# A four-layer graph network on one core: index columns staged two groups ahead, edge attributes loaded one stage earlier

### What is the reference?

```python
def _L0_gnn_ref(source, target, features, hood_coords, Wd1, bd1, g1, b1, Wd2, bd2, g2, b2, W1, W2, W3):
    ...
    d = jax.nn.gelu(layer_norm(x @ Wd1 + bd1, g1, b1), approximate=False)
    d = jax.nn.gelu(layer_norm(d @ Wd2 + bd2, g2, b2), approximate=False)
    w1 = features @ W1
    ...
    logits = w1[target] - w2[source] + d
    ...
x = _layernorm(x + _L0_gnn_ref(src, dst, x, edge_attr_3, ...), axis=-1)
x = _layernorm(x + _L1_gnn_ref(x, ..., edge_index), axis=-1)
x = _layernorm(x + _L2_gnn_ref(x, src, dst, L2_gnn_W, L2_gnn_b), axis=-1)
x = _layernorm(x + _L3_gnn_ref(x, edge_index, ...), axis=-1)
```

### What was edited?

The buffer of the attributes, `attr`, is allocated around the first two stages; its memset and its four loads move from the second stage to the first, and the waits for them with it. The puts and gets take four pairs of staging tiles instead of two: the index column of group g + 2 is copied before the DMAs of group g are issued, and what group g - 2 gathered is copied to `pos` before those of group g. A trip of the loop is four groups, and the first and the last trip are written out.

```diff
         k.s4 = k.dram("s4", (EP, H)); k.d4 = k.dram("d4", (EP, H))
         k.s5 = k.dram("s5", (EP, C)); k.d5 = k.dram("d5", (EP, C))
 
-        index_stage(nc, k, a)
-        mlp_and_gram_stage(nc, k, a)
+        with nc.sbuf_tensor("attr", [P, QUARTER * CE], F32) as k.attr:
+            index_stage(nc, k, a)
+            mlp_and_gram_stage(nc, k, a)
         attention_stage(nc, k, a)
         mean_stage(nc, k)
         batch_norm_stage(nc, k)
...
                     n_loads.append(1)
                 for n, v in enumerate((dstp[1:EP + 1], dstp[2:EP + 2], a["srcp"], dstp[0:EP])):
                     sp.dma_start(ends[:, n, :], v.rearrange("(q e) -> q e", e=2 * P)).then_inc(ends_in, 16)
+                sp.wait_ge(attr_ones, 1)
+                for h in range(4):
+                    some = min(QUARTER, 2 * ITERS - h * QUARTER) * CE
+                    sp.dma_start(k.attr[32 * h:32 * h + 3, 0:some], a["attrT"][:, h * QUARTER * CE:h * QUARTER * CE + some])\
+                        .then_inc(attr_in, 16)
                 sp.wait_ge(zeros, 1)
                 for h in range(2):
                     rows = slice(C * h, C * h + C)
...
                     sp.dma_start(row(k.roots[n, :], EP).rearrange("a (q e) -> (a q) e", e=2 * P), rcut[n // 3][:, :])\
                         .then_inc(roots_out, 16)
                 sp.wait_ge(loaded, 16 * len(n_loads))
+                sp.wait_ge(attr_in, 64)
                 sp.wait_ge(filled, 16)
                 sp.wait_ge(roots_out, 16 * 9)
                 sp.wait_ge(bits_out, 16)
...
             @block.vector
             def _(dve):
                 v = nc.vector
+                v.memset(k.attr[:, :], 1.0).then_inc(attr_ones, 1)
                 dve.wait_ge(ends_in, 64)
                 v.tensor_tensor(k.lastq[:, :], ends[:, 0, :], ends[:, 1, :], ALU.not_equal).then_inc(esteps, 1)
                 v.tensor_tensor(k.sameq[:, :], ends[:, 0, :], ends[:, 3, :], ALU.is_equal)
...
 
     with Stage(nc, "mg") as g:
         edge = g.sb("edge", [P, NT], I32)
-        stage_i = [g.sb(f"stage_i{b}", [P, ST], I32) for b in range(2)]
-        stage_v = [g.sb(f"stage_v{b}", [P, ST], I32) for b in range(2)]
+        stage_i = [g.sb(f"stage_i{b}", [P, ST], I32) for b in range(4)]
+        stage_v = [g.sb(f"stage_v{b}", [P, ST], I32) for b in range(4)]
         part = -(-ITERS // 4)
-        quarter = 2 * part
-        attr = g.sb("attr", [P, quarter * CE])
+        attr = k.attr
         few = g.sb("few", [4, 2 * CE]); attr_cut = g.sem("attr_cut")
         z = g.sb("z", [P, NT * C], F32)
         zn = [g.sb(f"zn{b}", [P, CT * C]) for b in range(2)]
...
                 gp = nc.gpsimd
                 gp.iota(edge[:, :], pattern=[[P, NT]], base=0, channel_multiplier=1).then_inc(copied, 1)
                 pool.wait_ge(copied, 1)
-                pool.wait_ge(attr_in, 64)
                 bound = pool.to_reg(N - 1)
-
-                with pool.Fori(0, NT // (2 * ST)) as j:
-                    for b in range(2):
-                        at = bass.ds((2 * j + b) * ST, ST)
-                        pool.wait_ge(put_done[b], 16 * ST * j)
-                        gp.tensor_copy(stage_i[b][:, :], k.put[:, at])
-                        gp.tensor_copy(stage_v[b][:, :], edge[:, at]).then_inc(staged, 1)
-                        pool.wait_ge(staged, last_of(j, b))
-                        pool.sem_inc(passed, 1)
-                        for t in range(ST):
-                            gp.indirect_dma_start(
-                                out=k.where, out_offset=bass.IndirectOffsetOnAxis(ap=stage_i[b][:, t:t + 1], axis=0),
-                                in_=stage_v[b][:, t:t + 1], in_offset=None, bounds_check=bound,
-                                oob_is_err=False).then_inc(put_done[b], 16)
+                trips = NT // (4 * ST)
+                assert NT == 4 * ST * trips
+
+                def columns(j, m):
+                    return bass.ds((4 * j + m) * ST, ST)
+
+                def stage_put(j, m):
+                    gp.tensor_copy(stage_i[m][:, :], k.put[:, columns(j, m)])
+                    gp.tensor_copy(stage_v[m][:, :], edge[:, columns(j, m)]).then_inc(staged, 1)
+
+                def put(j, m):
+                    pool.wait_ge(staged, 4 * j + (m + 1))
+                    pool.sem_inc(passed, 1)
+                    for t in range(ST):
+                        gp.indirect_dma_start(
+                            out=k.where, out_offset=bass.IndirectOffsetOnAxis(ap=stage_i[m][:, t:t + 1], axis=0),
+                            in_=stage_v[m][:, t:t + 1], in_offset=None, bounds_check=bound,
+                            oob_is_err=False).then_inc(put_done[m % 2], 16)
+
+                def put_step(j, m):
+                    if not isinstance(j, int) or 4 * j + m + 2 < NT // ST:
+                        if not isinstance(j, int) or 4 * j + m >= 2:
+                            pool.wait_ge(put_done[m % 2], 16 * ST * (2 * j + m // 2))
+                        stage_put(j + (m + 2) // 4, (m + 2) % 4)
+                    put(j, m)
+
+                stage_put(0, 0)
+                stage_put(0, 1)
+                for m in range(4):
+                    put_step(0, m)
+                with pool.Fori(0, trips - 2) as j:
+                    for m in range(4):
+                        put_step(j + 1, m)
+                for m in range(4):
+                    put_step(trips - 1, m)
                 for b in range(2):
                     pool.wait_ge(put_done[b], 16 * NT // 2)
 
-                with pool.Fori(0, NT // (2 * ST)) as j:
-                    for b in range(2):
-                        at = bass.ds((2 * j + b) * ST, ST)
-                        gp.tensor_copy(stage_i[b][:, :], k.src[:, at]).then_inc(staged, 1)
-                        pool.wait_ge(staged, 2 * j + (NT // ST + b + 1))
-                        pool.wait_ge(copied, 2 * j + 1)
-                        pool.sem_inc(passed, 1)
-                        for t in range(ST):
-                            gp.indirect_dma_start(
-                                out=stage_v[b][:, t:t + 1], out_offset=None, in_=k.where,
-                                in_offset=bass.IndirectOffsetOnAxis(ap=stage_i[b][:, t:t + 1], axis=0),
-                                bounds_check=bound, oob_is_err=False).then_inc(got[b], 16)
-                    for b in range(2):
-                        pool.wait_ge(got[b], 16 * ST * j + 16 * ST)
-                        gp.tensor_copy(k.pos[:, bass.ds((2 * j + b) * ST, ST)], stage_v[b][:, :])\
-                            .then_inc(copied, 1)
+                def stage_get(j, m):
+                    gp.tensor_copy(stage_i[m][:, :], k.src[:, columns(j, m)]).then_inc(staged, 1)
+
+                def get(j, m):
+                    pool.wait_ge(staged, 4 * j + (NT // ST + m + 1))
+                    if not isinstance(j, int) or j > 0:
+                        pool.wait_ge(copied, 4 * j + (m - 2))
+                    pool.sem_inc(passed, 1)
+                    for t in range(ST):
+                        gp.indirect_dma_start(
+                            out=stage_v[m][:, t:t + 1], out_offset=None, in_=k.where,
+                            in_offset=bass.IndirectOffsetOnAxis(ap=stage_i[m][:, t:t + 1], axis=0),
+                            bounds_check=bound, oob_is_err=False).then_inc(got[m % 2], 16)
+
+                def keep(j, m):
+                    pool.wait_ge(got[m % 2], 16 * ST * (2 * j + m // 2 + 1))
+                    gp.tensor_copy(k.pos[:, columns(j, m)], stage_v[m][:, :]).then_inc(copied, 1)
+
+                def get_step(j, m):
+                    if not isinstance(j, int) or 4 * j + m >= 2:
+                        keep(j if m >= 2 else j - 1, (m - 2) % 4)
+                    if not isinstance(j, int) or 4 * j + m + 2 < NT // ST:
+                        stage_get(j + (m + 2) // 4, (m + 2) % 4)
+                    get(j, m)
+
+                stage_get(0, 0)
+                stage_get(0, 1)
+                for m in range(4):
+                    get_step(0, m)
+                with pool.Fori(0, trips - 2) as j:
+                    for m in range(4):
+                        get_step(j + 1, m)
+                for m in range(4):
+                    get_step(trips - 1, m)
+                keep(trips - 1, 2)
+                keep(trips - 1, 3)
 
             @block.sync
             def _(sp):
...
                         sp.dma_start(groups(node_rows(k.x1, 2 * q + b, p), NODE_ROWS // 2), twos(Z[w][b], p))\
                             .then_inc(x1_out[w][b], 16)
 
-                sp.wait_ge(ones_in, 1)
-                for h in range(4):
-                    some = min(quarter, 2 * ITERS - h * quarter) * CE
-                    sp.dma_start(attr[32 * h:32 * h + 3, 0:some], a["attrT"][:, h * quarter * CE:h * quarter * CE + some])\
-                        .then_inc(attr_in, 16)
                 load(0, 0)
                 load(1, 1)
                 def store_turned(q, w):
...
```

(8 more changed lines are left out.)

### What does the profiler show before the change?

How to read it: one execution, slowest core, us unless ns; L and a number is a source line. 1 busy time by engine, 2 the same in 40 slices (tenths; PEclk the granted TensorE clock), 3 DMA queues, 4 the chain that set the end, 5 groups by cost and what they waited for, 6 DMA issues and landing times. The chain is left out here.

```text
span 3824.7 us, 55730 instructions
## 1 busy us (share of the span) xinstructions
PE 2606.4 (68%) x13712; PEld 1803.5 (47%) x13712; DVE 2521.5 (66%) x4680; ACT 1692.7 (44%) x3887; POOL 2200.7 (58%) x2149
## 2 busy tenths in 40 slices
PE   3666882255554476788699858699979998999000
PEld 2666651122222355566555446566656665666000
DVE  5888541488888644466668866577756665788653
ACT  2555332143333200266567711266646665677221
POOL 3777777677777477300077700366654544776676
PEclk9777555577777666788788967899989999999555
DMA  4888302222222233355562224566655554443211
GB/s 102 223 214 219 136 5 65 47 67 67 67 67 67 60 79 80 74 132 132 125 150 88 63 61 96 119 170 179 168 142 152 137 152 116 108 118 96 55 47 30
DMA packets 901944, 408.53 MB, mean 107 GB/s; under 512 B 644319, under 2 KB 824021, under 8 KB 901856
## 3 DMA queue, kind: packets, MB, share of 16 engines
q1 hardware_dynamic: 837868, 379.90, 38.6%
q0 software_dynamic: 64000, 27.78, 4.0%
HBM read 256.36 MB, written 182.59 MB: 115 GB/s over the span
## 5 line engine op out<-in xcount | busy, mean ns | idle before, releaser
L1231 POOL DMA_INDIRECT g_W<-d,pos x400 | 439.0, 1097 | 583.5 <-DMA g_W<-s 474.4
L914 POOL DMA_INDIRECT at_W<-in_x,at_idx x400 | 447.0, 1117 | 118.9 <-issue 111.8
L3229 POOL DMA_INDIRECT rows<-d,pos x200 | 213.9, 1069 | 404.1 <-DMA rows<-s 342.0
L486 POOL DMA_INDIRECT where<-mg_stage_v,mg_stage_i x200 | 235.8, 1179 | 72.4 <-issue 56.3
L979 PE MATMUL at_pA<-ident,at_W 128*128 128x128 f32 x200 | 45.2, 366 | 335.3 <-DMA at_W<-in_x,at_idx 334.6
L1231 POOL DMA_INDIRECT ou_W<-d,pos x200 | 212.8, 1064 | 99.0 <-issue 55.4
L1231 POOL DMA_INDIRECT me_W<-d,pos x200 | 208.1, 1040 | 98.7 <-issue 60.6
L2928 POOL DMA_INDIRECT out<-ou_F,put x200 | 203.6, 1018 | 83.4 <-issue 60.7
L501 POOL DMA_INDIRECT mg_stage_v<-where,mg_stage_i x200 | 207.7, 1039 | 71.8 <-issue 55.0
L979 PEld LDWEIGHTS at_pA<-ident,at_W 128*128 128x128 f32 x200 | 29.0, 182 | 344.0 <-DMA at_W<-in_x,at_idx 290.5
L610 PE MATMUL mg_pXT<-ident,mg_z 128*128 128x128 f32 x388 | 82.8, 352 | 115.1 <-DVE mg_z L781 112.2
(11 more groups left out here) (550 smaller groups left out, 8492.1 us busy)
## 6 DMA issues: line engine op xcount, KB each, us to landing
mg_x<-in_x SPq DMA_DIRECT2D x97, 256.0 KB
x<-mg_z SPq DMA_DIRECT2D x97, 256.0 KB, 5.4
x1T<-mg_zt SPq DMA_DIRECT2D x97, 256.0 KB, 5.5
at_V<-mlp SPq DMA_DIRECT2D x100, 128.0 KB
s<-g_HS SPq DMA_DIRECT2D x50, 256.0 KB, 2.6
d<-g_HD SPq DMA_DIRECT2D x50, 256.0 KB, 3.5
g_W<-s SPq DMA_DIRECT2D x50, 256.0 KB, 3.1
g_D<-d SPq DMA_DIRECT2D x50, 256.0 KB
```

The source lines that it names most:

```text
L486: gp.indirect_dma_start(out=k.where, out_offset=bass.IndirectOffsetOnAxis(ap=stage_i[b][:, t:t + 1], axis=0), in_=stage_v[b][:, t:t + 1], ...
L914: gp.indirect_dma_start(out=W[w][b][:, (2 * t + h) * C:(2 * t + h + 1) * C], out_offset=None, in_=a["x"], in_offset=bass.IndirectOffsetOnA ...
L1231: nc.gpsimd.indirect_dma_start(out=slot(w, b, t), out_offset=None, in_=table, in_offset=bass.IndirectOffsetOnAxis(ap=k.pos[:, c:c + 1], ax ...
L3229: nc.gpsimd.indirect_dma_start(out=k.rows[:, c * C:c * C + C], out_offset=None, in_=k.d2, in_offset=bass.IndirectOffsetOnAxis(ap=k.pos[:, ...
```

### How long did it take before?

| | us |
|---|---|
| median of 3 runs | 3845.74 (3810.42 to 3846.14) |
| the profiled execution | 3826.47 (span 3824.7) |
| busy PE, DVE, ACT, POOL | 2606.4, 2521.5, 1692.7, 2200.7 |
| mean granted clock of TensorE | 0.782 of full speed |

### What happened to the run time?

The edit saved 1.3% of the run time.

| | before | after |
|---|---|---|
| median, us | 3841.97 (3803.3 to 3846.14, 10 runs) | 3784.61 (3762.01 to 3808.51, 10 runs) |
| profiled execution, us | 3826.47 (span 3824.7) | 3764.71 (span 3762.9) |
| mean granted clock in it | 0.782 | 0.791 |

The ratio is 0.9867, with a 95% interval of 0.9829 to 0.9906. Here the kernel before has seven more runs than the three whose median, 3845.74 us, stands above. Between the two profiled executions lie 61.8 us. Two places of the trace hold nearly all of it.

What follows compares the result with a forecast made beforehand. The prediction took GpSimd's scatter and gather chain to end the second stage before the change and the MLP chain after it. From 3845.7 us less 28, with a little for the spread of runs, it gave 3813 us, range 3783 to 3833.

Steps and rivals of the forecast that it cites:

- the forecast of no more than 1%: Whole kernel: time within 1% of before, given 0.59; faster by over 1% 0.38, slower by over 1% 0.03.
- 28 us for the stage: End of the second stage: MLP chain ends near 655 us in place of GpSimd's 683.5, a gain of 28 us.
- some 5 for the spread: Whole kernel: earlier runs spread over 36 us, median at their upper end, so a little more was taken off.
- Which chain ends the stage: Second stage: GpSimd alone holds it back by about 21 us before; after the change the MLP chain ends it.
- GpSimd's own saving: Second stage's puts and gets: start 15.6 us earlier, waits 34 us less; chain ends about 50 us earlier, near 634.
- The MLP's shift: Second stage: x loads issued near 40.5 instead of 45.5 us, without the attributes in their way; 7 us taken.
- the exit of the stage: Second stage's end: GpSimd's final copy at 683.5 us set against MLP end near 655, including two microseconds for the store's landing.

### Why the range held the time and the forecast of no more than 1% did not

The main cause of the measured outcome: the second stage ends 39 us earlier (the attention stage starts at 652.94 instead of 692.00 us), because GpSimd's chain of scatters and gathers, which alone ended it, starts 14.0 us earlier and is 53.8 us shorter, until the MLP chain ends the stage. The rest of the 57 us between the first medians goes with the clock granted to TensorE, which differs from execution to execution of one program.

I predicted 3813 us, from 3845.7 less 28 us for the stage and some 5 for the spread, in a range of 3783 to 3833. The measured 3784.61 us lies in it by only 1.6 us, and 28 us below the forecast: 11 us of that are the stage, 4 us the lower median of the kernel before over ten runs, and the rest, some 14 us, is luck with the clock, beyond the 5 us that I had allowed. A second comparison, on another chip, gave 3807.43 against 3840.99 us. I gave 0.59 to a change within 1% and 0.38 to a gain over 1%; the ratios were 0.9867 (0.9829 to 0.9906) and 0.9898 (0.9858 to 0.9939). What the stage gives is 1.0% by itself, just on that border.

- **Which chain ends the stage.** I said that GpSimd ends the second stage before the change and the MLP after it. This was right. With GpSimd's last copy at 683.34 us the attention stage started 8.5 us behind it; after the change GpSimd's last copy is at 615.50 us and it idles 37.24 us. Putting five groups of unread gathers behind the changed kernel's GpSimd part moved the next stage from 652.94 to 685.77 us.
- **The two halves.** The attributes' move alone brought 19.2 us at the stage's end, the staging alone 24.4 us, both together 39.1 us. They do not quite add, since each is cut off by another chain: with the move alone GpSimd stays last, with the staging alone the MLP is last and has not become earlier (its last activation came 4 to 5 us later, for a reason that is not shown).
- **GpSimd's own saving.** I took 50 us (15.6 from the earlier start, 34 from shorter waits); it was 67.8 us (14.0 and 53.8). The puts, the scatters, took 288 us instead of 319, from first issue to last end, and the gets, the gathers, from their first copy to the last one's end, 281 instead of 305. I had priced only the waits seen in the timeline of the gets (0.86 us behind the copy of an index column, 1.39 us for a trip's last gather), 34 us for both. Being low here cost the forecast nothing, because nearly 30 us of it are unseen.
- **The MLP's shift.** I took 7 us; it was 9.9 us by the last store's issue (659.92 to 650.07) and 10.9 us at the end of the dense part, where the second activation table is loaded (411.89 to 401.03). The index stage became 7.6 us longer, not 6: the memset began at 2.32 us rather than right at the start, and the small loads on SyncE that wait for it started at 9.61 us instead of 2.34. Against that the first x load no longer shared the queues with the attributes: the six loads took 7.07 us to issue instead of 14.04, and VectorE had the first x at 45.32 us instead of 56.17.
- **The term that failed: the exit of the stage.** I subtracted the landing of the last store from GpSimd's last copy, 683.5 less 655, as if both were followed by the same exit. They are not. The sequencer's records show a drain on GpSimd behind its part, and it is on the path only when GpSimd is last:

```profile
L466 POOLq DRAIN  x1: 7509/7509/7509, 683.5 to 683.5; - x1
```

  The row is the kernel before (ns: shortest, median, longest; first and last start). After the change it is still there, and hidden behind the MLP:

```profile
L475 POOLq DRAIN  x1: 7659/7659/7659, 615.5 to 615.5; - x1
...
L475 SPq DRAIN  x1: 13/13/13, 651.9 to 651.9; - x1
```

  So the exit took 8.5 us behind GpSimd (683.5 to 692.0) and 1.1 us behind SyncE (651.8 to 652.9), and the difference, 7.4 us, I left out. SyncE was also done at 651.8 us and not at 655. With these 3.2 us the sum of 28.5 us becomes 39.1, which is what the trace shows.
- **The clock.** I allowed a little for the spread of the runs, with the right sign. The changed kernel took 3808.5 us at a mean granted clock of 0.778 and 3762.0 at 0.792, with nothing else changed. One later stage, the second attention stage, has 874 matmuls and no line of the change; in the first two profiles it took 226.3 us at 0.76 before and 202.0 at 0.91 after, and in a second profile of the changed kernel 238.8 at 0.70.
```profile
460.00:500.00 40.00, 37.38 (x108) 24.50 (x109) 19.99 (x53) 10.76 (x27) 28.84 (x33) 0.50 0.02 0
```

- **How much is clock.** Executions of the two kernels with the same mean clock lie 27 to 42 us apart, at the nine clocks that both had, among them 36 at 0.776, 37 at 0.783, 27 at 0.786, 39 at 0.787. Straight lines through all of them (51 executions of before, 18 of after, about 3 us for each 0.001 of clock) are 35 us apart at 0.782. That is a little too low, since the end of the stage that the change removes ran at the low clock:

```profile
660.00:692.00 32.00, 0.00 (x0) 0.00 (x0) 0.00 (x0) 0.00 (x0) 16.13 (x19) 0.50 0.03 4
```

  Without 39 us at 0.50 the mean clock rises by up to 0.003 with nothing else changed, up to 9 us by these lines (an estimate from this row). So the comparison gives 35 to 44 us, which fits the 39 us of the stage. The means of all timed runs, 3834.1 us (61 runs) and 3790.1 (16), are 44 us apart. Of the first difference of medians, 57.4 us, some 13 to 18 us were luck; the second comparison gave 33.6 us. Whether the earlier start of the later stages also makes a good clock a little more likely stays open: the spread within one kernel, 47 us, is too large for that. The changed kernel with five unread groups of gathers added, in which the next stage starts 32.8 us later, lies only 27 us above the changed kernel by such lines; the same effect on the mean clock would add up to 7 us (an estimate in the same way).

Stretches of the second attention stage, two in the execution of before and then one in that of after (columns: stretch, length, busy PE, PEld, DVE, ACT, POOL, granted clock, DMA share, GB/s), show the clock in the same stage:

```profile
2220.00:2240.00 20.00, 4.73 (x22) 2.76 (x22) 14.49 (x43) 1.70 (x2) 0.00 (x0) 0.50 0.12 26
...
2280.00:2300.00 20.00, 17.61 (x79) 12.75 (x78) 11.12 (x15) 2.81 (x7) 0.00 (x0) 0.70 0.45 95
```

```profile
2240.00:2260.00 20.00, 14.97 (x100) 11.36 (x99) 15.15 (x18) 2.77 (x10) 0.00 (x0) 1.00 0.54 113
```

At 0.70 TensorE ran 79 matmuls in 20 us and was busy longer than at 1.00 with 100.

### What carries over to other kernels?

When several chains run into a barrier, list the end of each and what follows it up to the barrier, an engine's own drain among it; the gain of shortening the last one is the distance to the next, plus the exit that only the last one had. Start what lies in front of both chains earlier, and the second limit moves as well. And where executions of one program differ by 1.2%, compare the start times of the stages in the traces and the times at equal clock, before a part of the difference is put down to the change; idle time that is removed raises the mean clock by itself.

### What was not expected of the hardware?

- A GpSimd part that ended in indirect DMAs and a copy had a drain of 7.5 to 7.7 us in the kernel before, in the changed one and with either half of the change alone; with five more groups of gathers behind it, where it ended in waits for them and without a copy, the drain took 2.5 us. Why is not shown.
- The puts gained 30 us. The staging alone gave 22 of them, though it removes only 14 us of waiting (72.4 us of idle time in front of the puts before, 58.6 with it), and the attributes' move alone, which changes no put, gave 6.6. Most of the rest is in the DMAs' own records: 235.8 us busy before for 200 puts, 228.4 with the staging alone, 230.1 with the move alone, 220.7 with both. Why the same puts get shorter is not shown.
- The same stage in the same program took 202.0 us at a granted clock of 0.91 and 238.8 us at 0.70.
- A clock of 0.50 was granted through over 100 us of the edge MLP, with TensorE recorded busy 37 us of each 40.
